# Where the gathers of events stand on GpSimd: one row ahead of the pairs' numbering, and the head's pick one mixing step later

## The chip, the cores and the metric

The kernel runs on one core of a Trainium2 chip. The metric is the device time of one execution in microseconds (us). An execution's time is compared with others by the median of several. Of the kernel before, three runs gave 818.03, 821.74 and 823.71 us.

## What is computed

One layer of a graph network on 6250 nodes of 256 values, with 100,000 edges (`src`, `dst`, and an angle `edge_weight`). Cut to what matters here:

```python
def rotations(x, theta, i, j):            # the edges, in their order
    mat = eye(256)
    for e in range(100000):               # an index past 255 reads row 255,
        ri, rj = mat[i[e]], mat[j[e]]     # and what it would write is dropped
        mat[i[e]] = cos(theta[e]) * ri - sin(theta[e]) * rj
        mat[j[e]] = sin(theta[e]) * ri + cos(theta[e]) * rj
    return x @ mat.T

def mix(f):                               # f: (6250, 256)
    query, key = f @ W_qk + b_qk
    lam = softmax(key, over the nodes).T @ (f @ W_v + b_v)
    return query @ batch_norm(lam)        # with gamma, beta

def ffn(x):                               # 8 experts of 512, the best 2 for each node
    w = softmax(top_k(x @ Wr + br, 2))
    return sum over e of w[e] * (gelu(x @ W1[e] + b1[e]) @ W2[e] + b2[e])

xn = layernorm(x)
x = x + rotations(xn, edge_weight, src, dst) + mix(xn)
x = x + ffn(layernorm(x))
```

The kernel must find, in the order of the edges, those that touch it (the edges come sorted by `dst`, so many of these stand at the head of the list), and turn them into a 256x256 matrix.

## The kernel before, in words

All five engines run one program each, written out by hand and linked by semaphores; nothing reorders it. An engine runs its instructions in the order of the code, so the place of a call is its place in the queue. Three threads of work meet in the first 200 us.

The mixing runs over 13 groups of nodes: first a tail of 106 rows, then 12 groups of 512 (`NG12` is 12). For one group ScalarE normalizes the rows (L978); TensorE transposes them into PSUM (`turn_in`, L2195, eight transposes); ScalarE copies them out (L1006); TensorE multiplies by the key weights (`keys`, L2204, eight matmuls of 128x512); VectorE takes the new running maxima (`maxima`, L1334 to L1344); ScalarE takes the exponentials (L1026); TensorE transposes these (`turn_exps`, L2215) and ScalarE copies them out (L1016); TensorE weighs the rows by them (`weigh`, L2225, sixteen matmuls); VectorE adds that to the running sum (`weighted_sum`, L1357), scaled by what the maxima changed. The next key product waits for the exponentials of the group before (`exp_done`), so the groups form a chain, and TensorE's parts of neighbouring groups are laid into each other. Each TensorE result is announced by a semaphore (`xT_psum`, `keys_psum`, `exT_psum`, `mix_psum`), raised by the last matmul of its part.

The edges are numbered beside it. VectorE counts the events (edges that touch the matrix) in the head of the list and in its rest, and finds for each of 42 columns of 128 slots in which block of the list its events lie (`block_of`). GpSimd then gathers these blocks, one indirect DMA per column: `gather_rest(b)` (L798) has 11 columns in each of three parts, from `erec_d` in DRAM (128 rows of 64 words), and `gather_head` (L804) nine columns from `hrec_d` (128 rows of 80 words). Each part has a semaphore, `ev0` to `ev2` and `ev3`. `erec_d` and `hrec_d` are written by SyncE; `gather_head` waits for `hrec_out`.

GpSimd also numbers the pairs (edges with two different rows below 256): L846 turns the running counts into numbers once VectorE has taken the totals (`PAIRS_READ`), L849 makes the pair records when ScalarE's sines are there. SyncE waits for the first of these and writes the block ends to `ends_d` (L563, four words of each partition), loads them again in one row for all partitions (L566), writes all counts to `incl_d` (L568), and then the pair records to `rec_d` (L572). ScalarE's search for the steps' places (L986) waits for the ends, and GpSimd's `gather_blocks` and `gather_pairs` (L764 to L787) for the search.

VectorE picks the events out of the gathered blocks, between its parts of the mixing. `pick_rest(b)` and `pick_head` (L1488 to L1493) are a mark, a comparison, a difference, a product and a sum each. `event_rows` (L1512 to L1533) makes the fields of all 42 columns from the picked words and needs all four picks. The end of VectorE's part of the mixing reads:

```python
mix_step(NG12 - 2)
...
pick_rest(2)
pick_head()
mix_step(NG12 - 1)
event_rows()
mix_step(NG12)
weighted_sum(NG12)
```

where `mix_step(q)` begins with the weighted sum of an earlier group and the sums of exponentials, and ends with the maxima of group q. After this VectorE, TensorE and GpSimd rank the events, compose the rotations into a matrix, apply it and run the experts. The gathers of the experts and their rows (L896, L909, L918) are GpSimd's too, but far behind.

Of the kernel before, what the change touches and what calls it, by code (L numbers as in the profile page):

```python
# [21 lines left out]
def gnn_layer(nc, x, src, dst, edge_weight, W_qk, b_qk, W_v, b_v, bn_gamma, bn_beta,  # L22
              gamma, beta, Wr, br, W1, b1, W2, b2, out):

    N, D = x.shape
    NE = src.shape[0]
    NX, _, H = W1.shape
    KB = D // P
    NT = (N + P - 1) // P
# [52 lines left out]
    with ctx:  # L82
# [298 lines left out]
        S = {}  # L381
# [33 lines left out]
        def settle(eng):  # L415

            eng.sem_inc(S["dve_settled"] if eng is nc.vector else S["pool_settled"], 1)
# [88 lines left out]
        NG12 = FULL // 4  # L506
# [136 lines left out]
        def _(pool):  # L643
# [152 lines left out]
            def gather_rest(b):  # L796
                for c in range(HC + b * RB, HC + (b + 1) * RB):
                    nc.gpsimd.indirect_dma_start(  # L798
                        out=events_r[:, c - HC, :], out_offset=None, in_=erec_d.rearrange("(b l) r -> b (l r)", l=BK),
                        in_offset=bass.IndirectOffsetOnAxis(ap=block_of[:, c:c + 1], axis=0)).then_inc(S[f"ev{b}"], 16)  # L800

            def gather_head():
                for c in range(HC):
                    nc.gpsimd.indirect_dma_start(  # L804
                        out=events_h[:, c, :], out_offset=None, in_=hrec_d.rearrange("(b l) r -> b (l r)", l=BK),
                        in_offset=bass.IndirectOffsetOnAxis(ap=block_of[:, c:c + 1], axis=0)).then_inc(S["ev3"], 16)
# [34 lines left out]
            pool.wait_ge(S["erec_out"], 48)  # L841
            pool.wait_ge(S["xn_ready"], 7)
            settle(pool)
            gather_rest(0)
            pool.wait_ge(S["edge_dve"], PAIRS_READ)
            link(TSp(inclc, inclc, sums3[0:EP, 0:1], 2.0, ALU.add, ALU.mult))  # L846
            pool.sem_inc(S["edge_pool"], 1)
            pool.wait_ge(S["sines"], 9)
            link(TTp(rec[:, :, 3], d_f, sine, ALU.mult))  # L849
            pool.sem_inc(S["edge_pool"], 1)  # L850
            gather_rest(1)
            gather_rest(2)
            pool.wait_ge(S["hrec_out"], 32)
            settle(pool)
            gather_head()
            pool.wait_ge(S["incl_out"], 48)
            nc.gpsimd.memset(a_cz, 0.0)
            gather_blocks()
# [427 lines left out]
        def _(dve):  # L1286
# [67 lines left out]
            def weighted_sum(q):  # L1354
                dve.wait_ge(S["mix_psum"], q + 1)
                for kb in range(KB):
                    last = STT(Pacc[:, kb, :], Pacc[:, kb, :], alpha2[:, kb:kb + 1], bank[6][:, kb * D:(kb + 1) * D],  # L1357
                               ALU.mult, ALU.add)
                last.then_inc(S["mix_acc"], 1)
            def mix_step(q):  # L1360

                if q > 0:
                    weighted_sum(q - 1)
                if q == 4:
                    number_blocks()
                sum_exps(q)
                if q + 1 <= NG12:
                    maxima(q + 1)
# [126 lines left out]
            def pick_rest(b):  # L1495

                at = slice(b * RB, (b + 1) * RB)
                dve.wait_ge(S[f"ev{b}"], 16 * RB)
                pick(RB, events_r[:, at, :].rearrange("p c (l w) -> p c l w", w=REC), REC, slots[:, HC + b * RB:HC + (b + 1) * RB], past_r, mask_r, picked_r, words_r[:, at, :])
                if b == 2:  # L1500
                    dve.sem_inc(S["edge_dve"], 1)

            def pick_head():

                dve.wait_ge(S["ev3"], 16 * HC)
                pick(HC, events_h.rearrange("p c (l w) -> p c l w", w=HREC), HREC, slots[:, 0:HC], past_h, mask_h, picked_h, words_h)
# [310 lines left out]
            last.then_inc(S["M_ready"], 1)  # L1817
            dve.wait_ge(S["xn_ready"], NG12 + 1)
            pick_rest(2)
            pick_head()  # L1820
            mix_step(NG12 - 1)
            event_rows()
            mix_step(NG12)
            weighted_sum(NG12)
# [828 lines left out]
```

## Time and profile before

| what | value |
|---|---|
| three runs: lowest, median, highest | 818.03, 821.74, 823.71 us |
| the profiled execution | 818.78 us |
| its span in the trace | 816.9 us |
| mean granted clock of TensorE | 0.908 |
| TensorE busy (matmuls) | 661.9 us, 81% of the span |
| TensorE weight loads | 556.2 us, 68% |
| VectorE busy | 507.5 us, 62% |
| ScalarE busy | 434.9 us, 53% |
| GpSimd busy | 405.2 us, 50% |

The span is the time from the first to the last recorded instruction of the profiled execution; the execution's own time has 1.9 us around it. Busy times of engines overlap, and a share of the span is a mean over stages with different limits. In the rows below PE is TensorE, ACT ScalarE, DVE VectorE, POOL GpSimd, and SPq the queue of DMA issues on SyncE. "R" in a row is any of the four large regions of SBUF in which the kernel keeps its tiles, "banks" the PSUM banks. A row of a timeline gives the start of a group of equal instructions, the time from its start to its end or of its work, and in square brackets the idle time of the engine ahead of it and what ended that. "remote" there, like "another core or an unknown queue" in the chain, means that the profile saw no instruction that released it; "issue" that the engine waited for nothing that the profile shows.

### The profile page before, as it was taken

Reading aid. Unit: us, or ns where it says so; the run is one execution under the profiler, and the core shown is the slowest. Engines: PE = TensorE matmul, PEld = TensorE weight load, DVE = VectorE, ACT = ScalarE, POOL = GpSimd, SP = SyncE. Lnnn points to the kernel's source line nnn. Section 1 sums busy time; section 2 is a strip of 40 time slices with the busy share of each in tenths; the row PEclk is TensorE's granted clock in tenths of the full one; section 3 lists DMA queues with packets and bytes.
Section 4 is the critical chain, followed back from the end, with each engine's and each line's share of the span. In section 5 each row is a group of like instructions: output and inputs, shape, how many; then the busy total and the mean of one; then the engine's idle time right before and its main releaser. Section 6 shows DMA issues by size and latency. Waiting matters only on the chain.

```text
span 816.9 us, 18085 instructions
## 1 busy us (share of the span) xinstructions
PE 661.9 (81%) x4055; PEld 556.2 (68%) x4056; DVE 507.5 (62%) x1933; ACT 434.9 (53%) x1218; POOL 405.2 (50%) x493
## 2 busy tenths in 40 slices
PE   6577998375448896723999899889997999999996
PEld 4355675253247774513888788779996999999995
DVE  5999485369967676853344343434445777777774
ACT  6357663238504167652554554546664666566653
POOL 7674337514503125661366566543225656666654
PEclk8789899785569999965999999999999999999999
DMA  6920006204540045544234333322222333333321
GB/s 189 235 77 8 14 12 135 25 11 147 177 142 1 1 133 184 164 150 114 92 112 124 111 101 107 105 84 70 66 67 72 104 102 109 98 97 105 102 94 61
DMA packets 60749, 79.72 MB, mean 98 GB/s; under 512 B 15719, under 2 KB 49381, under 8 KB 60319
## 3 DMA queue, kind: packets, MB, share of 16 engines
q1 hardware_dynamic: 45145, 43.27, 18.8%
q0 software_dynamic: 14976, 35.38, 13.6%
q10 hardware_dynamic: 576, 0.54, 0.2%
q14 instruction: 40, 0.33, 0.1%
q8 instruction: 12, 0.20, 0.1%
HBM read 47.53 MB, written 33.13 MB: 99 GB/s over the span
## 4 chain that ended last, share of the span: by engine, by line
PE 52%; DVE 21%; issue 9%; another core or an unknown queue 6%; DMA 5%; ACT 3%; SPq 2%; DVEq 1%; POOL 1%; ACTq 0%; POOLq 0%
PE banks L2597 18%; PE banks L2607 17%; PE banks L2225 3%; PE banks L2204 3%; PE banks L2588 2%; DMA first_d<-R,dest_now 2%; PE banks L2549 1%; DVE R L1993 1%; DVE R L1737 1%; DVE topi L2019 1%; DMA R<-send_d 1%; DVE R L1299 1%; PE banks L2215 1%; ACT R L978 1%
## 5 line engine op out<-in xcount | busy, mean ns | idle before, releaser
L2607 PE MATMUL banks<-R 128*128 x848 | 202.8, 382 | 13.9 <-ACT R L1261 13.9
L2597 PE MATMUL banks<-R 128*128 128x128 f32 x1696 | 211.2, 278 | 2.1 <-ACT R L1248 1.2
L1261 ACT ACTIVATE R<-banks,b1c 128x128 f32<-128x128 f32 x424 | 141.7, 368 | 122.3 <-PE banks L2597 86.8
L2597 PEld LDWEIGHTS banks<-R 128*128 128x128 f32 x1696 | 201.8, 195 | 3.3 <-issue 1.7
L2607 PEld LDWEIGHTS banks<-R 128*128 128x128 f32 x848 | 153.5, 191 | 33.1 <-issue 16.5
L896 POOL DMA_INDIRECT send_d<-R,slot_all x98 | 95.8, 978 | 57.6 <-issue 39.3
L2112 DVE COPY R<-R 128x1024 f32 x106 | 74.6, 704 | 76.2 <-issue 41.2
L1248 ACT ACTIVATE R<-banks,bet_c,gam_c 128x128 f32<-128x128 f32 x212 | 85.5, 457 | 63.9 <-PE banks L2588 59.2
L909 POOL DMA_INDIRECT first_d<-R,dest_now x54 | 63.0, 1166 | 113.9 <-DVE R L2117 102.6
L909 POOL DMA_INDIRECT out_dram<-R,dest_now x52 | 63.9, 1229 | 32.1 <-issue 26.6
L918 POOL DMA_INDIRECT R<-first_d,get_now x52 | 54.0, 1038 | 50.9 <-DVE get_now L2094 28.3
L2117 DVE TENSOR_TENSOR R<-banks,R 128x256 f32<-128x256 f32 x54 | 22.9, 424 | 75.4 <-PE banks L2607 41.1
L2225 PE MATMUL banks<-R 128*128 128x256 f32 (+1 forms) x196 | 53.2, 432 | 19.0 <-issue 9.9
L2225 PEld LDWEIGHTS banks<-R 128*128 128x128 f32 (+1 forms) x196 | 42.0, 220 | 27.5 <-issue 17.2
L2588 PE MATMUL banks<-ident,R 128*128 128x128 f32 x212 | 42.3, 282 | 15.0 <-DMA R<-send_d 14.9
L2549 PE MATMUL banks<-comb,R 128*128 128x274 f32 (+1 forms) x196 | 53.4, 402 | 0.0
L2204 PE MATMUL banks<-R 128*128 128x512 f32 (+1 forms) x104 | 51.0, 639 | 0.6 <-ACT R L1006 0.6
L2588 PEld LDWEIGHTS banks<-ident,R 128*128 128x128 f32 x212 | 29.7, 145 | 28.4 <-DMA R<-send_d 11.7
L1260 ACT ACTIVATE R<-R 128x256 f32 x106 | 43.9, 414 | 2.7 <-DVE R L2137 2.7
L2106 DVE TENSOR_SCALAR R<-R 128x256 f32<-128x256 f32 x106 | 43.1, 406 | 0.0
L2549 PEld LDWEIGHTS banks<-comb,R 128*128 128x128 f32 (+1 forms) x196 | 34.6, 194 | 9.6 <-issue 0.5
L798 POOL DMA_INDIRECT R<-erec_d,R x33 | 34.1, 1033 | 11.5 <-issue 9.4
(543 smaller groups left out, 990.3 us busy)
## 6 DMA issues: line engine op xcount, KB each, us to landing
R<-send_d SPq DMA_DIRECT2D x106, 131.0 KB
R<-in_L_ffn_W_dram SPq DMA_DIRECT2D x16, 512.0 KB
R<-in_x_dram SPq DMA_DIRECT2D x14, 512.0 KB, 4.9
R<-in_x_dram SPq DMA_DIRECT2D x5, 1024.0 KB, 11.1
send_d<-zrow SPq DMA_DIRECT2D x14, 131.0 KB, 5.1
send_d<-R,slot_all POOLq DMA_INDIRECT x98
erec_d<-R SPq DMA_DIRECT2D x1, 1400.0 KB
rec_d<-R SPq DMA_DIRECT2D x1, 1400.0 KB
```

The costliest lines, as they stand in the source:

```text
L896: nc.gpsimd.indirect_dma_start(out=send_d, out_offset=bass.IndirectOffsetOnAxis(ap=slot_all[0:r, t, c:c + 1], axis=0), in_=row_all[0:r, t, ...
L909: nc.gpsimd.indirect_dma_start(out=into, out_offset=bass.IndirectOffsetOnAxis(ap=dest_now[b][:, :], axis=0), in_=yb[b], in_offset=None, bo ...
L918: nc.gpsimd.indirect_dma_start(out=firsts[b], out_offset=None, in_=first_d, in_offset=bass.IndirectOffsetOnAxis(ap=get_now[b][:, :], axis= ...
L1248: last = nc.scalar.activation(xmT[b][:, kb * P:(kb + 1) * P], bank[b][:, kb * P:(kb + 1) * P], ACT.Identity, bias=bet_c[:, kb:kb + 1], sca ...
L1261: last = nc.scalar.activation(hT[b][:, c, :], bank[2 + 2 * b + c // 2][:, (c % 2) * P:(c % 2 + 1) * P], ACT.Gelu, bias=b1c[:, bass.ds(e, 1 ...
L2112: nc.vector.tensor_copy(w1c[b].rearrange("p k h -> p (k h)"), w1s[:, bass.ds(e, 1), :, :].rearrange("p a k h -> p (a k h)"))\
L2204: last = mm(bank[2 + db][:, 0:W], wk[:, kb, db * P:(db + 1) * P], xnT[:, kb, bass.ds(tile_at(q) * P, W)], start=(kb == 0), stop=(kb == KB ...
L2225: last = mm(bank[6][:, kb * D:(kb + 1) * D], exT[0:r, t, kb * P:(kb + 1) * P], xng[b][0:r, t, :], start=(t == 0), stop=(t == nt - 1))
L2549: last = mm(into, xnT[:, kb, at:at + r], comb[:, kb, :], start=False, stop=(kb == KB - 1))
L2588: last = tr(bank[b][:, kb * P:(kb + 1) * P], xm[b][:, kb * P:(kb + 1) * P], ident[:, :])
L2597: last = mm(bank[2 + 2 * b + c // 2][:, (c % 2) * P:(c % 2 + 1) * P], w1c[b][:, kb, c * P:(c + 1) * P], xmT[b][:, kb * P:(kb + 1) * P], st ...
L2607: last = mm(bank[6 + b][:, 0:D], hT[b][:, c, :], w2s[:, bass.ds(e, 1), c, :].rearrange("p a h -> p (a h)"), start=(c == 0), stop=(c == H / ...
```

## The change

On GpSimd `gather_rest(1)`, `gather_rest(2)`, the wait for `hrec_out` and `gather_head` move ahead of the pairs' numbering: all 42 gathers stand in one row, and L846 and L849 (L850 and L853 in the changed kernel) behind them. On VectorE `pick_head` moves behind `mix_step(NG12 - 1)`, so that it stands directly ahead of `event_rows`. No instruction is added or dropped among these, and SyncE's, ScalarE's and TensorE's programs are as they were.

```diff
--- before.py
+++ after.py
@@ -841,18 +841,17 @@
             pool.wait_ge(S["erec_out"], 48)
             pool.wait_ge(S["xn_ready"], 7)
             settle(pool)
-            gather_rest(0)
+            for b in range(3):
+                gather_rest(b)
+            pool.wait_ge(S["hrec_out"], 32)
+            settle(pool)
+            gather_head()
             pool.wait_ge(S["edge_dve"], PAIRS_READ)
             link(TSp(inclc, inclc, sums3[0:EP, 0:1], 2.0, ALU.add, ALU.mult))
             pool.sem_inc(S["edge_pool"], 1)
             pool.wait_ge(S["sines"], 9)
             link(TTp(rec[:, :, 3], d_f, sine, ALU.mult))
             pool.sem_inc(S["edge_pool"], 1)
-            gather_rest(1)
-            gather_rest(2)
-            pool.wait_ge(S["hrec_out"], 32)
-            settle(pool)
-            gather_head()
             pool.wait_ge(S["incl_out"], 48)
             nc.gpsimd.memset(a_cz, 0.0)
             gather_blocks()
@@ -1817,8 +1816,8 @@
             last.then_inc(S["M_ready"], 1)
             dve.wait_ge(S["xn_ready"], NG12 + 1)
             pick_rest(2)
+            mix_step(NG12 - 1)
             pick_head()
-            mix_step(NG12 - 1)
             event_rows()
             mix_step(NG12)
             weighted_sum(NG12)
```

On GpSimd, from the last multiplication of the edges' preparation on, there stood before (R are regions of SBUF, `erec_d` and `hrec_d` the records of all and of the head's edges in DRAM, `s_` marks a semaphore):

```order
L798 DMA R<-erec_d,R 128x64 [waits s_pool,s_xn_ready,s_edge_dve,s_erec_out]
L798 DMA R<-erec_d,R 128x64 x10
L846 TENSOR_SCALAR R<-R,sums 125x800 [waits s_edge_dve]
L849 TENSOR_TENSOR R<-R 125x800 [waits s_pool,s_sines]
L798 DMA R<-erec_d,R 128x64 [waits s_pool]
L798 DMA R<-erec_d,R 128x64 x21
L804 DMA R<-hrec_d,R 128x80 [waits s_hrec_out]
L804 DMA R<-hrec_d,R 128x80 x8
L857 MEMSET R 128x3 [waits s_incl_out]
```

and in the same place stands now:

```order
L798 DMA R<-erec_d,R 128x64 [waits s_pool,s_xn_ready,s_edge_dve,s_erec_out]
L798 DMA R<-erec_d,R 128x64 x32
L804 DMA R<-hrec_d,R 128x80 [waits s_hrec_out]
L804 DMA R<-hrec_d,R 128x80 x8
L850 TENSOR_SCALAR R<-R,sums 125x800 [waits s_edge_dve]
L853 TENSOR_TENSOR R<-R 125x800 [waits s_pool,s_sines]
L856 MEMSET R 128x3 [waits s_pool,s_incl_out]
```

The numbering, with its waits for VectorE's totals and the sines, has moved behind 31 gathers and behind the wait for the head's records.

On VectorE, from the end of the third pick of the rest to the maxima of the last group but one, there stood before (`grp_m` is a group's maxima, `ssum` the running sum of exponentials):

```order
L1493 TENSOR_REDUCE R<-R 128x44 [waits s_dve_own]
L1488 MEMSET R 128x9 [waits s_dve_own,s_ev3]
L1489 TENSOR_TENSOR R<-R 128x9x16 [waits s_dve_own]
L1490 TENSOR_TENSOR R<-R 128x144 [waits s_dve_own]
L1491 TENSOR_TENSOR R<-R 128x720 [waits s_dve_own]
L1493 TENSOR_REDUCE R<-R 128x45 [waits s_dve_own]
L1357 SCALAR_TENSOR_TENSOR R<-R,alpha,banks 128x256 [waits s_mix_psum,s_dve_own]
L1357 SCALAR_TENSOR_TENSOR R<-R,alpha,banks 128x256
L1348 SCALAR_TENSOR_TENSOR ssum<-ssum,alpha 128x2 [waits s_exp_done]
L1350 SCALAR_TENSOR_TENSOR ssum<-ssum,gsum 128x2 [waits s_dve]
L1351 SCALAR_TENSOR_TENSOR alpha<-alpha 128x2
L1334 TENSOR_REDUCE grp_m<-banks 128x1 [waits s_keys_psum,s_dve]
```

and now, from the end of these maxima to `event_rows`:

```order
L1342 SCALAR_TENSOR_TENSOR ebias<-ebias,bk_c 128x2 [waits s_dve]
L1343 SCALAR_TENSOR_TENSOR run_m<-new_m 128x2
L1487 MEMSET R 128x9 [waits s_ev3]
L1488 TENSOR_TENSOR R<-R 128x9x16 [waits s_dve_own]
L1489 TENSOR_TENSOR R<-R 128x144 [waits s_dve_own]
L1490 TENSOR_TENSOR R<-R 128x720 [waits s_dve_own]
L1492 TENSOR_REDUCE R<-R 128x45 [waits s_dve_own]
L1511 TENSOR_SCALAR R<-R 128x9 [waits s_dve_own]
```

The five instructions of the head's pick have passed a weighted sum and the maxima of one group, and the wait for the head's gathers (`s_ev3`) with them; VectorE's line numbers are one lower in the changed kernel.

## Rows read from the trace of the kernel before

**Rows 1.** Chain of waits from 121 to 162 us, shares of that stretch by line.

```profile
by line: another core or an unknown queue 69.8%; issue 12.8%; ACT R L978 7.8%; ACT R L1026 6.5%; ACT R L1006 4.5%; ACT R L1016 3.8%; ACT alpha L1024 0.7%; ACTq L413 0.0%
```

**Rows 2.** Timeline of TensorE: start, us, line, operation, count, idle time before and its releaser.

```profile
81.50 6.38 PE L2225 MATMUL banks<-R 128*128 128x256 f32 x16 [5.56 <-issue]
...
107.22 3.60 PE L2204 MATMUL banks<-R 128*128 128x512 f32 x8
...
116.53 3.60 PE L2204 MATMUL banks<-R 128*128 128x512 f32 x8
...
119.97 1.04 PE L2195 MATMUL banks<-ident,R 128*128 128x128 f32 x8
...
125.17 3.60 PE L2204 MATMUL banks<-R 128*128 128x512 f32 x8
...
137.76 5.29 PE L2204 MATMUL banks<-R 128*128 128x512 f32 x8
...
144.94 1.09 PE L2195 MATMUL banks<-ident,R 128*128 128x128 f32 x8 [1.88 <-ACT R L978]
...
165.57 5.23 PE L2204 MATMUL banks<-R 128*128 128x512 f32 x8
...
177.48 3.69 PE L2225 MATMUL banks<-R 128*128 128x256 f32 x16 [1.91 <-DVE R L1357]
```

**Rows 3.** Timeline of ScalarE, same columns.

```profile
87.92 2.08 ACT L978 ACTIVATE R<-R,nmr,rstd 128x256 f32<-128x256 f32 x4 [4.07 <-issue]
...
121.04 1.09 ACT L1006 ACTIVATE R<-banks 128x512 f32<-128x512 f32 x2 [2.15 <-issue]
...
161.24 1.08 ACT L1006 ACTIVATE R<-banks 128x512 f32<-128x512 f32 x2 [10.96 <-remote]
...
176.58 0.71 ACT L986 ACTIVATE R<-R,sought 128x500 bf16<-128x500 f32 x1
```

**Rows 4.** Timeline of VectorE, same columns.

```profile
157.02 1.29 DVE L1334 TENSOR_REDUCE grp_m<-banks 128x1 f32<-128x512 f32 x2 [12.93 <-issue]
...
162.77 0.07 DVE L1488 MEMSET R<- 128x9 f32 x1 [0.19 <-DVE R L1493]
...
166.12 0.87 DVE L1357 SCALAR_TENSOR_TENSOR R<-R,alpha,banks 128x256 f32<-128x256 f32 x2
...
176.47 0.87 DVE L1357 SCALAR_TENSOR_TENSOR R<-R,alpha,banks 128x256 f32<-128x256 f32 x2 [0.16 <-DVE bad L1533]
...
181.29 0.87 DVE L1357 SCALAR_TENSOR_TENSOR R<-R,alpha,banks 128x256 f32<-128x256 f32 x2 [3.62 <-PE banks L2225]
```

**Rows 5.** Timeline of GpSimd, same columns.

```profile
76.17 1.15 POOL L798 DMA_INDIRECT R<-erec_d,R  x1 [1.23 <-DVE R L1437]
...
88.92 0.94 POOL L798 DMA_INDIRECT R<-erec_d,R  x1 [0.30 <-issue]
...
113.13 0.93 POOL L846 TENSOR_SCALAR R<-R,sums 125x800 f32<-125x800 f32 x1 [23.26 <-DVE sums L1473]
...
114.24 1.90 POOL L849 TENSOR_TENSOR R<-R 125x800 f32<-125x800 f32 x1 [0.18 <-POOL R L846]
...
116.93 0.99 POOL L798 DMA_INDIRECT R<-erec_d,R  x1 [0.79 <-POOL R L849]
...
157.09 0.94 POOL L804 DMA_INDIRECT R<-hrec_d,R  x1 [0.30 <-issue]
```

**Rows 6.** DMA issues on the SyncE queue, same columns.

```profile
119.19 0.31 SPq L558 DMA_DIRECT2D hrec_d<-R  x1
...
119.84 1.69 SPq L563 DMA_DIRECT2D ends_d<-R  x2
...
128.35 0.35 SPq L566 DMA_DIRECT2D R<-ends_d  x1
```

**Rows 7.** The gathers’ DMA queue, 78:90 then 142:162: packets, MB, share of 16 engines.

```profile
q0 software_dynamic: 320, 0.33, 12.3%
...
q0 software_dynamic: 448, 0.53, 25.2%
```

## What the change is predicted to do

> **What bounds the kernel now.** I read the chain of waits first, then the timelines of TensorE, ScalarE, VectorE and GpSimd between 60 and 200 us, then SyncE's DMA issues and the gathers' queue. Over the whole span TensorE is the busiest engine, but the change touches only the mixing stage and what follows it, so the question is which wait ends last there. Between 121 and 162 us the chain goes for 69.8% of 41 us, 28.6 us, to waits whose releaser the profile cannot name [rows 1].
>
> TensorE shows what such a wait is. The key products of one mixing step (L2204, eight matmuls) start at 107.22, 116.53 and 125.17 us: steps of 9.31 and 8.64 us, with TensorE nearly without a gap. The next two start at 137.76 and 165.57: steps of 12.59 and 27.81 us [rows 2]. In the long step TensorE's transposes at 144.94 end by their row at 146.03, and ScalarE's copy of them out of PSUM, which needs nothing else, starts at 161.24, after an idle time of 10.96 us [rows 2, 3]. The key products of 137.76 end by their row at 143.05, and VectorE's maxima start at 157.02 [rows 2, 4]. So results of TensorE reach the others up to 15 us after the end of their rows, and all wait in a ring: the next product needs the exponentials, these need the maxima.
>
> What runs just then is the row of 31 gathers on GpSimd, from 116.93 to 158.03 [rows 5], and in its first part SyncE's writes of the head's events, block ends, numbers and pair records [rows 6]. Before that the releases are prompt. The product of 81.50 ends at 87.88 and ScalarE's next row starts at 87.92, with the first 11 gathers (76.17 to 89.86) in flight and SyncE silent; the transposes of 119.97 end at 121.01, and the copy starts at 121.04, four gathers into the second row [rows 2, 3, 5]. The gathers themselves suffer too. Half of their queue's records are the 4-byte increments, which take almost nothing: the 160 data packets of 78 to 90 us took 12.3% of 16 times 12 us, 0.15 us each; the 224 of 142 to 162 took 25.2% of 16 times 20 us, 0.36 us each, though nothing else is on that queue [rows 7]. I read this as one disturbed stretch: it starts when SyncE's small writes (ends_d, four words a partition, from 119.84) meet the gathers, and lasts until the last gather has landed.
>
> **The change part by part.** (a) GpSimd's numbering of pairs (L846, L849) moves behind the gathers. Before, it ended the idle 23.26 us at 113.13, and 31 gathers followed from 116.93 [rows 5]. Now 33 gathers run from 76.17 at 1.25 us each (88.92 less 76.17 over ten), to 117.4. The head's nine then wait for hrec_d, which SyncE issues at 119.19 because VectorE's head factors end there [rows 6]; neither side of that changes. No row shows its landing; the bounds are the issue itself (119.5) and the 8.51 us that SyncE spent from the issue of ends_d to the next load behind it [rows 6], hence 119.5 to 128. I take 122, near the lower end, as it is one write in long rows, not two of single words. The nine need 11.3 us, to 133. In sum the gathers end 25 us earlier. Nothing is added: 42 gathers as before, and two instructions that took 0.93 and 1.90 us.
>
> (b) The numbering runs at 133 in place of 113.13, 20 us later, and SyncE's three writes behind it move with it: ends_d from 119.84 to 134, the load of the ends from 128.35 to about 142.5, the records to about 152. Queued behind SyncE's wait for the numbers are only these and, much later, the weights. The first reader is ScalarE's search, at 176.58 before [rows 3]; 20 us earlier is 156.6, 14 us after the load is issued. So this costs nothing, and its cover is those 14 us.
>
> (c) The mixing steps. If the disturbed stretch goes, two steps of 9.31 follow the products of 125.17, and the last key products start at 143.79 in place of 165.57: 21.78 us gained. The picks lie in VectorE's gaps: their gathers have landed 10 us or more before each.
>
> (d) The tail. From the last key products (165.57) to the end of the last weighted sum (181.29 and 0.87) it took 16.59 us [rows 2, 4]. Two things change in it. The product took 5.23 us, after idle time on TensorE, in place of 3.60 [rows 2]; without the idle time it gains 1.63. And the head's pick, which filled 162.77 to 166.12 before the last maxima [rows 4], now stands behind them, in front of event_rows and of the weighted sum (176.47) that the last product of TensorE waits for: TensorE's 1.91 us of idle time at 177.48 are named as VectorE's [rows 2, 4]. Nothing hides the pick there, so its 3.35 us count in full. The tail becomes 16.59 - 1.63 + 3.35 = 18.31 us, and ends at 143.79 + 18.31 = 162.10 in place of 182.16: 20.06 us earlier. What follows (ranks, composites, experts) hangs on this end and moves as a whole: GpSimd's search and fields start from ScalarE's search, which moves along.
>
> (e) What stays of the disturbance. SyncE's writes of (b) now fall on the last two or three steps, without gathers beside them, and 22 gathers fall on the steps between 90 and 117, without writes. No row shows either for long. The bounds are nothing (the prompt releases of 87.92 and 121.04) and the whole 21.78 us. I take 3.28 us, the loss of the step 125.17 to 137.76 (12.59 less 9.31): it is the step in which the writes were under way, and the loss is near the lower end, to which the rows with only one of the two kinds of traffic are nearer.
>
> Sum: 818.78 us (the profiled execution; its span is 816.9, and 1.9 lies around it) - 20.06 + 3.28 = 802.0. The median of the three runs, 821.74, is 2.96 above the profiled execution, so I put half of that, 1.5, on this and on every time below: 803.5.
>
> **The rivals.** First: the late releases are not the overlap's. Either the gathers make them wherever they stand, and the 31 that now stand between 90 and 133 cost the same 21.78 us there; or they belong to TensorE and its receivers, and stay where they are. Both give 818.78 + 3.35 for the pick + 1.5 = 823.6. For it speaks that the worst step ran when SyncE had nothing in flight but gathers were [rows 2, 6, 7]; against it the 11 gathers of 76.17 to 89.86 with prompt releases and short packets [rows 2, 3, 5, 7], though few results of TensorE fall into that time. A rule points the same way. The Trainium skill, SBUF — State Buffer, section "Who interferes with whom", says that a DMA never contends with a compute engine and that TensorE and ScalarE never wait on anyone for a port. By that rule the gathers cannot be what holds TensorE back, moving them returns nothing, and the time is the 823.6 just worked out; the trace shows 10.96 us of such waiting beside the gathers, so I leave it within this rival's chance.
>
> Second, the slower end: both kinds of traffic delay TensorE's results, each by itself. The place is TensorE's increments for ScalarE and VectorE: those of the steps between 90 and 133 wait behind the gathers, which keeps the 21.78 us, and those of the last two steps behind SyncE's writes, at 3.28 us each. That gives 818.78 + 3.35 + 6.56 + 1.5 = 830.2. It decides once the copies after the transposes start more than 3.69 us late in every step: only the weighing product (3.69) can stand in for them, as two rows of transposes, the key products and it (2 x 1.04 + 3.60 + 3.69 = 9.37) already fill a step of 9.31 [rows 2]. For it speaks that VectorE's wait at 157.02 ended with no write in flight; against it, again 87.92 and 121.04 [rows 3, 4].
>
> Third, the numbering becomes the late one: ScalarE's search waits for the ends, and the one-hot rows queued behind it wait too. It decides if SyncE's load of the ends lands after 156.6, so 14 us later than I put its issue; each further microsecond then costs one. Ten more would give 803.5 + 10 = 813.5.
>
> **How the numbers follow.** The forecast has 0.64 (its own range 796 to 812), the first rival 0.21, the second 0.12, the third 0.03. About 1%, 8 us, is what a measurement here can tell from no change: under 812.1 is faster, over 828.5 slower. Faster takes the forecast, 0.64, same the first and third, 0.24, slower the second, 0.12. The range starts at 796: no disturbance left and the pick hidden after all, 818.78 - 20.06 - 3.35 + 1.5 = 796.9, less a little. It ends at 826, above the first rival's 823.6; the second stays outside.
>
> **What would show it.** Right: 33 gathers in one row on GpSimd from 76 us, the head's after about 122, L850 at about 133; key products that start 9 to 10 us apart up to about 145; no unnamed wait of ScalarE over 4 us; VectorE's last pick between the last maxima and event_rows, with TensorE idle some 5 us before its last weighing product; the last weighted sum ending at 162 to 166. Wrong: unnamed waits that moved to 90 to 120 with the gathers (first rival), that also stand at 134 to 150 (second), or a search of ScalarE that waits for the load of the ends (third).

## The result, and the profile after

The changed kernel takes 831.3 us (median of 16 runs, 825.12 to 836.28) where the kernel before takes 823.28 (16 runs). The ratio is 1.0109, with a 95% interval of 1.0079 to 1.0138: slower by 1.1%. The prediction was 803.5 us, faster by 2%. Ratios, here and below, leave out runs more than 1.5% above the fastest run of the same kernel (by this rule three of the 16 of before here; the medians alone give 1.0097).

In the profiled executions the span went from 816.9 to 827.3 us, 10.4 more. Of these, 0.98 stand ahead of the stage (the sixth key products start at 72.45 in place of 71.47), 4.31 in the seven mixing steps up to the last key products (98.41 us from start to start in place of 94.10), 4.19 in the tail from there to the end of the last weighted sum (20.78 in place of 16.59), and 0.92 behind it.

The timeline of TensorE in the changed kernel, answering to [rows 2] (start, us, line, operation, count, idle time before and its releaser; line numbers are one lower than before):

```profile
72.45 3.60 PE L2203 MATMUL banks<-R 128*128 128x512 f32 x8
...
82.49 5.95 PE L2224 MATMUL banks<-R 128*128 128x256 f32 x16 [5.57 <-issue]
88.27 1.04 PE L2214 MATMUL banks<-ident,R 128*128 128x128 f32 x8
89.15 3.60 PE L2203 MATMUL banks<-R 128*128 128x512 f32 x8
92.58 1.04 PE L2194 MATMUL banks<-ident,R 128*128 128x128 f32 x8
93.80 3.72 PE L2224 MATMUL banks<-R 128*128 128x256 f32 x16 [0.19 <-issue]
123.94 1.97 PE L2214 MATMUL banks<-ident,R 128*128 128x128 f32 x8 [26.42 <-ACT R L1025]
...
144.79 3.60 PE L2203 MATMUL banks<-R 128*128 128x512 f32 x8
...
153.43 3.60 PE L2203 MATMUL banks<-R 128*128 128x512 f32 x8
...
162.22 3.60 PE L2203 MATMUL banks<-R 128*128 128x512 f32 x8
...
170.86 3.60 PE L2203 MATMUL banks<-R 128*128 128x512 f32 x8
...
184.55 6.10 PE L2224 MATMUL banks<-R 128*128 128x256 f32 x16 [5.31 <-DVE R L1356]
```

Up to 97 us TensorE runs as before; then it stands still for 26.42 us. Behind that the key products start 9.78 and 9.31 us apart, and from 144.79 on 8.64 to 8.79, as they should. The last product waits 5.31 us for VectorE and then takes 6.10 us.

ScalarE and VectorE show what TensorE waited for. First ScalarE's timeline, answering to [rows 3], then VectorE's, answering to [rows 4]:

```profile
88.47 2.08 ACT L977 ACTIVATE R<-R,nmr,rstd 128x256 f32<-128x256 f32 x4 [3.63 <-PE banks L2224]
92.67 1.09 ACT L1015 ACTIVATE R<-banks 128x512 f32<-128x512 f32 x2 [2.12 <-remote]
121.37 1.08 ACT L1005 ACTIVATE R<-banks 128x512 f32<-128x512 f32 x2 [27.62 <-remote]
...
180.25 0.71 ACT L985 ACTIVATE R<-R,sought 128x500 bf16<-128x500 f32 x1
```

```profile
88.47 0.87 DVE L1356 SCALAR_TENSOR_TENSOR R<-R,alpha,banks 128x256 f32<-128x256 f32 x2 [6.55 <-PE banks L2224]
...
103.23 1.29 DVE L1333 TENSOR_REDUCE grp_m<-banks 128x1 f32<-128x512 f32 x2 [13.55 <-remote]
...
123.69 0.87 DVE L1356 SCALAR_TENSOR_TENSOR R<-R,alpha,banks 128x256 f32<-128x256 f32 x2 [15.29 <-remote]
...
176.54 0.07 DVE L1487 MEMSET R<- 128x9 f32 x1
...
179.91 0.17 DVE L1511 TENSOR_SCALAR R<-R 128x9 f32<-128x9 f32 x1
...
183.53 0.87 DVE L1356 SCALAR_TENSOR_TENSOR R<-R,alpha,banks 128x256 f32<-128x256 f32 x2 [0.16 <-DVE bad L1532]
```

The transposes of 92.58 end by their row at 93.62, and ScalarE's copy of them, which needs nothing else, starts at 121.37, after 27.62 us. The key products of 89.15 end by their row at 92.75, and VectorE's maxima start at 103.23; the weighing product of 93.80 ends at 97.52, and its sum starts at 123.69. These are the waits without a releaser of before, now in one piece that begins 30 us earlier. The head's pick stands in the tail as forecast: 176.54 to 179.91, 3.37 us.

In the timeline of GpSimd, answering to [rows 5], and in SyncE's issues, answering to [rows 6], the reason why everything behind came late can be followed:

```profile
77.16 1.15 POOL L798 DMA_INDIRECT R<-erec_d,R  x1 [1.23 <-DVE R L1436]
...
118.22 0.94 POOL L798 DMA_INDIRECT R<-erec_d,R  x1 [0.30 <-issue]
148.04 0.94 POOL L804 DMA_INDIRECT R<-hrec_d,R  x1 [28.88 <-DMA hrec_d<-R]
...
160.34 0.94 POOL L804 DMA_INDIRECT R<-hrec_d,R  x1 [0.30 <-issue]
161.32 0.94 POOL L850 TENSOR_SCALAR R<-R,sums 125x800 f32<-125x800 f32 x1
162.44 2.78 POOL L853 TENSOR_TENSOR R<-R 125x800 f32<-125x800 f32 x1 [0.18 <-POOL R L850]
```

```profile
145.47 0.31 SPq L558 DMA_DIRECT2D hrec_d<-R  x1
...
162.34 1.69 SPq L563 DMA_DIRECT2D ends_d<-R  x2
170.13 0.35 SPq L566 DMA_DIRECT2D R<-ends_d  x1
```

The 33 gathers run from 77.16 to 119.16, as forecast. But VectorE makes the head's factors between two of its mixing steps, and these stood still, so SyncE issued the head's records at 145.47 in place of 119.19, and the numbering ran at 161.32. From 70 us up to that issue SyncE issued nothing, and from 70 to 120 us the gathers' queue alone moved anything, so the late results need none of SyncE's writes.

The chain of waits from 88 to 122 us says the same in a line, where [rows 1] had 69.8% of 41 us:

```profile
by line: another core or an unknown queue 87.3%; ACT R L977 4.7%; ACT R L1015 3.2%; issue 3.0%; PE banks L2224 1.9%; ACT R L1005 1.8%
```

87.3% of 34 us is 29.7 us, against 28.6 before. The last of those waits ends at 121.35, 2.2 us after the row of gathers has ended on GpSimd.

### The profile page after: what moved, and what is told of

It reads as the page before. It is cut to its first block, busy times and chain, and to the rows that moved or that the text cites. A ratio compares the mean times of both kernels' runs of the same rounds, so it can differ in the third digit from the quotient of the medians.

```text
span 827.3 us, 18084 instructions
## 1 busy us (share of the span) xinstructions
PE 655.8 (79%) x4055; PEld 554.8 (67%) x4056; DVE 506.6 (61%) x1933; ACT 435.7 (53%) x1218; POOL 405.4 (49%) x493
## 4 chain that ended last, share of the span: by engine, by line
PE 53%; DVE 19%; issue 10%; DMA 6%; another core or an unknown queue 6%; SPq 2%; DVEq 1%; ACT 1%; POOL 1%; ACTq 0%; POOLq 0%
PE banks L2596 18%; PE banks L2606 17%; PE banks L2224 4%; PE banks L2203 3%; PE banks L2587 2%; PE banks L2548 2%; DMA first_d<-R,dest_now 2%; DMA R<-in_x_dram 2%; DMA R<-send_d 1%; DVE R L1992 1%; DVE R L1736 1%; PE banks L2214 1%; DVE R L1298 1%; DVE R L1751 1%
## 5 line engine op out<-in xcount | busy, mean ns | idle before, releaser
L2203 PE MATMUL banks<-R 128*128 128x512 f32 (+1 forms) x104 | 47.6, 602 | 0.6 <-ACT R L1005 0.6
L2214 PE MATMUL banks<-ident,R 128*128 128x128 f32 (+1 forms) x98 | 15.2, 303 | 35.1 <-ACT R L1025 35.1
```

Of the source, the lines that this page charges most:

```text
L2203: last = mm(bank[2 + db][:, 0:W], wk[:, kb, db * P:(db + 1) * P], xnT[:, kb, bass.ds(tile_at(q) * P, W)], start=(kb == 0), stop=(kb == KB ...
```

## The experiments

The theory after the result, A: an unbroken row of many gathers on GpSimd holds TensorE's results back, wherever it stands. Rivals: TensorE and its receivers are late by themselves, without the gathers (B); each gather costs a fixed time, however far apart (C); SyncE's writes beside the gathers are needed for it, as I had predicted.

The kernels ran in four groups of four, each beside the kernel before on the same chip; its median was 823.37, 830.66, 823.1 and 831.2 us in the four groups, each on another chip, and ratios are to the runs of the same group. In five kernels (eleven gathers, half the words, plain DMAs, rows in order, half the rows) the events are not those of the input, and what follows the mixing takes another time too: with the rows in order, below, the span is 837.2 us against the changed kernel's 827.3, with the same mixing stage. So of these kernels only the stage is compared.

**The parts apart.** The first kernel leaves out VectorE's edit, the second GpSimd's:

```diff
 # e1_gathers_only, against the changed kernel
-            mix_step(NG12 - 1)
             pick_head()
+            mix_step(NG12 - 1)
 # e2_pick_only, against the kernel before
-            pick_head()
             mix_step(NG12 - 1)
+            pick_head()
```

> GpSimd's part of the change alone; the head's pick stays where it was before. Theory A (a long unbroken row of gathers holds TensorE's results back, wherever the row stands; the pick costs its 3.35 us in the tail): the unnamed wait of some 27 us on ScalarE stays at 93 to 121 us, and the time is 2 to 3 us under the changed kernel, 828 to 829.5. Rival (the pick in the tail is the whole loss): the wait may stay, but the time is that of before, 823.

> The head's pick alone is moved, GpSimd as before. Theory A: the late results stand at 125 to 161 us as before, and the pick counts in full behind them, 823.3 + 3.35 = 826.6. Rival (the stall before it covers the pick, or TensorE's slower products do): 823 to 824.

The gathers alone: 828.37 us, ratio 1.0067 (1.0033 to 1.01), with a wait of 26.2 us on ScalarE. The time is the one expected, 2.9 us under the changed kernel. The pick alone: 829.32, ratio 1.0082 (1.004 to 1.0124), 6 us over before in place of 3.35; its interval begins just at the expected 3.3. The profiled run of this kernel, at 835.14 us the slowest of its ten, shows why it says little: its seven steps take 102.95 us where those of before take 94.10, with GpSimd's order the same. So the size of the disturbance can differ by 9 us between profiled runs with one order on GpSimd, and the pick's price can't be read from this time.

**Fewer gathers, and the same gathers further apart.**

```diff
 # e3_eleven, against the changed kernel
-            for b in range(3):
-                gather_rest(b)
+            gather_rest(0)
...
-                dve.wait_ge(S[f"ev{b}"], 16 * RB)
-                pick(RB, events_r[:, at, :]
+                dve.wait_ge(S["ev0"], 16 * RB)
+                pick(RB, events_r[:, 0:RB, :]
 # e4_spaced, against the changed kernel, in the loop of gather_rest
+                    link(nc.gpsimd.memset(events_h[:, :, :], 0.0))
```

`link` makes the next instruction wait for the memset.

> The changed kernel without the second and third part of the rest's gathers (22 of 33): the picks of these parts read the first part's blocks, so the rotation matrix is not that of the input. Theory A: with 11 gathers in a row and later nine no result of TensorE comes more than 4 us late, the key products start 8.6 to 9.4 us apart from 80 us on, and the time falls by most of 27.6 us, to 802 to 808. Rival B (the late results belong to TensorE and its receivers, not to the gathers): an unnamed wait of over 15 us stays near 93, and the time is 828 to 832.

> The changed kernel with a memset of GpSimd behind each of the 33 gathers of the rest (its target is the head's event tile, which the gathers behind fill anew), so that they stand about 2.2 us apart in place of 1.25 and end near 150 us. Theory A, in the form that the density of the row is what matters: no result over 4 us late; the head's pick then waits for its gathers until about 163, and the time is 810 to 820. Rival C (every gather costs TensorE's results a fixed time, however far apart): the unnamed waits come to 25 us or more in sum, spread over 90 to 150, and the time is 830 or more.

With 11 gathers the stage is undisturbed but for one wait of 1.9 us: the seven steps take 70.13 us (the whole time, 810.75 us, lies over the 802 to 808 expected, with another rotation in it). With all 33, a gather every 1.95 us, there is no unnamed wait on ScalarE or VectorE at all, and the seven steps take 70.37 us. That kernel runs in 813.21 us, ratio 0.9887 (0.9805 to 0.9969). B and C fall: the gathers do it, and at this distance they don't. The timeline of GpSimd in the spaced kernel, and the row of TensorE where the gain goes that is left over:

```profile
81.70 0.95 POOL L798 DMA_INDIRECT R<-erec_d,R  x1 [0.27 <-POOL R L801]
82.66 0.72 POOL L801 MEMSET R<- 128x720 f32 x1
83.65 0.95 POOL L798 DMA_INDIRECT R<-erec_d,R  x1 [0.27 <-POOL R L801]
...
146.54 0.95 POOL L805 DMA_INDIRECT R<-hrec_d,R  x1 [0.82 <-POOL R L801]
...
157.42 0.95 POOL L805 DMA_INDIRECT R<-hrec_d,R  x1 [0.30 <-issue]
```

```profile
143.23 3.60 PE L2204 MATMUL banks<-R 128*128 128x512 f32 x8
...
169.44 6.55 PE L2225 MATMUL banks<-R 128*128 128x256 f32 x16 [9.73 <-DVE R L1357]
```

The last key products start at 143.23, which is what I had forecast for the changed kernel (143.79). But the head's gathers now end at 158.37, VectorE's last pick waits for them, and TensorE's last product waits 9.73 us for VectorE.

**What it is in a gather.** Three kernels keep the row unbroken and take something away: half the words of each row, the scattered reading, half the rows. A fourth has plain DMAs. The edits are cut here: the first and the third also clear the target once ahead of the row, and the second fills `idx` there.

```diff
 # e5_half_rows: blocks of 8 records, 32 words
-out=events_r[:, c - HC, :], in_=erec_d.rearrange("(b l) r -> b (l r)", l=BK)
+out=events_r[:, c - HC, 0:BK * REC // 2], in_=erec_d.rearrange("(b l) r -> b (l r)", l=BK // 2)
 # e10_rows_in_order: idx holds 0 to 127
-in_offset=bass.IndirectOffsetOnAxis(ap=block_of[:, c:c + 1], axis=0)
+in_offset=bass.IndirectOffsetOnAxis(ap=idx[:, 0, 0:1], axis=0)
 # e11_half_the_rows
-out=events_r[:, c - HC, :], ... ap=block_of[:, c:c + 1]
+out=events_r[0:P // 2, c - HC, :], ... ap=block_of[0:P // 2, c:c + 1]
 # e8_direct
-nc.gpsimd.indirect_dma_start(out=events_r[:, c - HC, :], ...)
+nc.gpsimd.dma_start(out=events_r[:, c - HC, :], in_=erec_d[0:P * BK, :].rearrange("(b l) r -> b (l r)", l=BK))
```

> The changed kernel with 32 words in place of 64 fetched by each of the 33 gathers of the rest (blocks of half the length are read, so the events are not those of the input), in the same unbroken row; GpSimd clears their target once ahead of them, some 2 us. Theory A1 (the number of gathers, or of rows they ask for, in a stretch of time is what holds TensorE back): an unnamed wait of 20 us or more stays, and the time is 829 to 834. Theory A2 (the bytes do it): the waits come to under 14 us, half of 27.6, and the time is under 817.

> The changed kernel, with the same index column for all 33 gathers of the rest: the blocks 0 to 127 in order, so the events are not those of the input. Theory A3 (the indexed DMA itself holds TensorE's results back, whatever it reads): an unnamed wait of 20 us or more near 93 as in the changed kernel, and a time at or over that of before. Rival (the scattered reading from DRAM does it): no late results, and a time 1 to 3% under before, as with the plain DMAs.

> The changed kernel with 64 in place of 128 rows in each of the 33 gathers of the rest (the events of the slots 64 to 127 of each column are left out); the target is cleared once ahead, some 2 us. If the number of gathers issued in a stretch counts: an unnamed wait of 20 us or more stays near 93, a time at or over that of before. If the rows they ask for count: waits under 14 us in sum, and a time under before.

> The changed kernel with a plain DMA from GpSimd of 128 rows of 64 words in place of each of the 33 gathers of the rest (the first 128 blocks each time, so the events are not those of the input): the same bytes and rows into the same place, without the reading of indices. If it is a row of GpSimd's DMAs of any kind that holds TensorE back: an unnamed wait of 20 us or more near 93, 829 to 834. If it is the indexed reading: no late results, 800 to 808.

The waits of ScalarE from 76 to 170 us (line, releaser: us in total, times, the longest), first with rows read in order, then with half the rows:

```profile
ACT R L1006 <- remote: 27.0, 1, 27.0
```

```profile
ACT R L1006 <- remote: 29.7, 1, 29.7
```

Both keep the whole of it, 27.0 and 29.7 us. With half the words it stands in two pieces, of which the profile puts one down to "issue", although the transposes that the copy waits for end at 90.09 by their row:

```profile
110.02 1.09 ACT L1006 ACTIVATE R<-banks 128x512 f32<-128x512 f32 x2 [22.04 <-issue]
...
122.01 2.07 ACT L978 ACTIVATE R<-R,nmr,rstd 128x256 f32<-128x256 f32 x4 [9.48 <-remote]
```

The seven steps take 98.08, 99.87 and 101.69 us, where the changed kernel's take 98.41 (whole times 838.6, 841.25 and 843.99). So halving the bytes or the rows asked for takes nothing away, nor does reading them in order. With plain DMAs, on the other hand, no unnamed wait is left on either engine, and the seven steps take 71.51 us (whole time 817.59, over the 800 to 808 expected), though GpSimd issues them more than twice as close. The rows of GpSimd and, below, of ScalarE:

```profile
77.21 17.56 POOL L798 DMA_DIRECT2D R<-erec_d  x33 [0.92 <-DVE R L1435]
```

```profile
89.59 2.07 ACT L976 ACTIVATE R<-R,nmr,rstd 128x256 f32<-128x256 f32 x4 [4.45 <-PE banks L2223]
...
94.78 1.08 ACT L1004 ACTIVATE R<-banks 128x512 f32<-128x512 f32 x2 [2.15 <-PE banks L2193]
```

33 in 17.56 us is one every 0.53 us, and they move the same bytes from and to the same places as the kernel with the rows in order. This row is over at 94.77, so only the results of 89 to 95 us fall into it; they are taken within 0.1 us. The changed kernel's first late results, of 89.31 and 92.75, stand no further behind the start of its row (12 and 16 us; here 12 to 18). It is the indexed DMA, and how many of them stand close together.

**How close is too close, and whether the time or the stop counts.** The spaced kernel does two things: it makes time between gathers, and no gather stands ready behind another, as each waits for a memset. The following kernels shorten the one and take the other away.

```diff
 # in the loop of gather_rest, against the changed kernel
 # e6_short_gap
+                    link(nc.gpsimd.memset(events_h[:, 0:4, :], 0.0))
 # e13_tiny_waited
+                    link(nc.gpsimd.memset(events_h[:, 0:1, 0:1], 0.0))
 # e15_gap_unwaited: four, at addresses of their own, no wait between
+                    clear = nc.gpsimd.memset(events_h[:, at // 80, at % 80:at % 80 + 1], 0.0)
```

> As the spaced kernel, with a shorter memset of GpSimd behind each gather (4 of the 9 columns): a gather about every 1.55 us in place of 1.25 (changed kernel) or 1.95 (spaced kernel). If the limit lies under that rate, no late results, the rest's gathers end near 129 us and the head's near 142, and the time falls under the spaced kernel's 813.2 by most of the 9.7 us that its TensorE waited for the head's pick: 803 to 806. If the limit lies between the two rates, late results come back in part: unnamed waits of 5 to 20 us from about 95 us on, and the time is 813 to 825.

> The changed kernel with a memset of one word in each partition behind each gather of the rest, and a wait for it: a gather about every 1.3 us in place of 1.25. If the rate is what counts: an unnamed wait of 15 us or more stays near 93, and the time is at or over that of before. If the stop of GpSimd between two gathers is what counts: no result over 4 us late, the rest's gathers end near 121, and the time is that of the kernel with the short gap or a little less, 0.972 to 0.985 of before.

> The changed kernel with four memsets of one word in each partition behind each gather, at addresses of their own and without a wait between: a gather about every 1.5 to 1.7 us, and no stop. If the rate counts: no result over 4 us late, as with the short gap, 0.972 to 0.985 of before. If the stop counts: an unnamed wait of 15 us or more near 93 in spite of the gap, at or over before.

From the timelines of GpSimd (start to start of gathers, without those that took longer), of TensorE (sixth to thirteenth key products) and the waits of ScalarE:

| kernel | a gather every | stop between | seven steps | longest unnamed wait of ScalarE | time to before (95%) |
|---|---|---|---|---|---|
| before | 1.25 us, 11 and then 31 | no | 94.10 us | 11.0 us | 1 |
| changed | 1.25, 33 and then 9 | no | 98.41 | 27.6 | 1.0109 (1.0079 to 1.0138) |
| four tiny memsets, no wait | 1.30 | no | 83.77 | 6.9 | 0.9847 (0.9791 to 0.9903) |
| one tiny memset, waited for | 1.33 | yes | 90.78 | 8.3 | 0.9981 (0.9943 to 1.0019) |
| short gap | 1.60 | yes | 71.34 | 4.3 | 0.9744 (0.9684 to 0.9804) |
| spaced | 1.95 | yes | 70.37 | none | 0.9887 (0.9805 to 0.9969) |

The stop alone is not enough: with it and 1.33 us late results stay, if smaller than the 15 us I had expected on ScalarE (8.3 there, 13.0 on VectorE). My expectation for the kernel without the stop missed in its own premise, as the four memsets made a gap of 0.05 us and not of 0.3; at 1.30 us it has late results too (6.9 us on ScalarE, 10.8 on VectorE), but smaller ones than the kernel at 1.33, and all its runs are faster than all of that kernel's. So between these two the rate alone does not decide, and why is open.

With a memset that is waited for, the limit lies between 1.33 and 1.60 us a gather. No kernel has 1.60 us without a stop, so that the time between gathers does it, and not time and stop together, is argued and not shown. The short gap's 809.48 us lies over the 803 to 806 that I had given for no late results.

What came just before counts as well. The one wait of 4.3 us left with the short gap stands at 141.75 to 146.03, while the head's nine gathers, which have no gap, follow on the 33. The same nine, behind a pause of 27 to 30 us, leave no unnamed wait in the changed kernel, in that with 11 gathers or in that with plain DMAs.

**An order that uses it.** Five more kernels vary where the numbering and the pick stand, with gaps:

```diff
 # e7_gaps_early_numbers: short gap; numbering ahead of the last 11 and the head's gathers
 # e9_gaps_pick_early: short gap behind the last 22 only, the head's pick where it was before
 # e12_before_with_gaps: the kernel before, short gap behind the last 22 only
 # e14_tiny_waited_pick_early: e13 with the head's pick where it was before
 # e16_short_gap_pick_early: e6 with the head's pick where it was before
```

> The short gaps, and the numbering put back ahead of the last 11 gathers of the rest and of the head's. If the short gap is enough: as the kernel with the short gap or 1 to 4 us less, 800 to 805, as ScalarE's search no longer waits for the ends that SyncE loads (10.75 us of idle time in the spaced kernel). If SyncE's writes beside gathers delayed TensorE after all, as I had it in the prediction: unnamed waits of 3 us or more behind 120 us, and no gain over the kernel with the short gap.

> The short gap behind the last 22 gathers of the rest only (the first 11 dense, as they always stood), and the head's pick back ahead of the last but one mixing step. The gathers should end near 137 us, so that the pick fits into VectorE's waits ahead of maxima near 147. If density is the cause and the first 11 are harmless as before: no unnamed wait over 4 us, the last product of TensorE waits 2 to 3 us for VectorE in place of 5.3, and the time is 2 to 5 us under the kernel with the short gap everywhere, a ratio to before of 0.965 to 0.985 (by how large the late results of before are on that chip). Rival: the dense first 11 leave TensorE's results of 88 to 93 us late, and the gain is lost again.

> The kernel before, nothing moved, with the short gap behind the last 22 gathers of the rest. If density is the cause: no unnamed wait over 4 us between 120 and 160, but the gathers now end near 165 and VectorE's picks wait for them, ahead of the last two maxima: the time is near that of before, a ratio of 0.985 to 1.005, and only the changed order with the gap gains. If the late results stay in spite of the gap (SyncE's writes beside the gathers make them, as I had it): unnamed waits of 10 us or more, ratio 1.00 to 1.02.

> The same with the head's pick back ahead of the last but one mixing step. If the stop counts: the gathers end near 134, the pick is hidden in VectorE's waits, and the time is 3 to 6 us under that of the kernel with the tiny memset and the late pick, 0.965 to 0.98 of before. If the rate counts: late results as with the late pick, at or over before.

> The kernel with the short gap (0.38 us of memset and a wait) behind all 33 gathers, and the head's pick back ahead of the last but one mixing step. No late results; the head's gathers end near 144, so the pick stands ahead of maxima that could start at 147 and delays them by 2 to 4 us, but the last product of TensorE waits some 3 us less for VectorE and runs at its shorter time: within 3 us of the kernel with the short gap and the late pick, 0.97 to 0.985 of before.

With the numbering early: 810.87 us, 0.9775 (0.9715 to 0.9834), no gain over the short gap alone (809.48): the head's gathers end 5 us later, and TensorE's last product waits 8.78 us. SyncE's writes stood beside gathers again, and no result came late there; the one wait of 3.5 us ends at 145 us, beside the head's dense nine and 13 us after the last of these writes was issued; the short gap alone has such a wait there without them.

With the first 11 dense: 807.83 us, 0.982 (0.9779 to 0.9861). The rival came true in part: results that end at 89 to 94 us by their rows come late, ScalarE waits 3.0 and 6.8 us, up to 101.37, and the seven steps take 79.02 us; the pick's return gives some of that back. The gathers beside these waits already came every 1.60 us, behind the 11 dense ones.

The kernel before with gaps has no unnamed wait, and is slower: 827.55, ratio 1.0061 (1.003 to 1.0091), just outside what I had given. The row of TensorE says where the gain went:

```profile
151.03 3.60 PE L2206 MATMUL banks<-R 128*128 128x512 f32 x8
174.89 5.67 PE L2227 MATMUL banks<-R 128*128 128x256 f32 x16 [20.26 <-DVE R L1359]
```

Its last gathers end at 167.3 us, VectorE's picks stand ahead of the last maxima and wait for them, and TensorE waits 20.26 us. With the tiny memset and the pick early the late results stay, as with the pick late. Its ten runs have a median of 826.27 us, 0.994 of before; the ratio of 0.9832 (0.9762 to 0.9901) comes from its three fastest alone, so no gain is shown. The short gap with the pick early takes 809.93, 0.9747 (0.9699 to 0.9795): the same as with the pick late. It was not free of late results, as I had expected: ScalarE waits 5.7 us up to 146.79, beside the head's dense nine. Both of these beat before by 2.5%, in groups in which before was at 831. In the groups where it was at 823 the spaced kernel gained 1.1%, at 813.21 us, and the one with the first 11 dense 1.8%, at 807.83. These two and the short gap never ran in one group, so which version is best is not decided.

## Why the prediction was wrong

**The reading of the disturbance failed, and with it steps (c) and (e).** I had read "one disturbed stretch: it starts when SyncE's small writes meet the gathers", and from this that the two steps behind 125.17 would run at 9.31 us once these were parted. The late results belong to the gathers alone. Where these were only 11, or came every 1.60 us or more from the first one on, or were plain DMAs, the last key products start at 142.5 to 144.3 us, so the 21.78 us were there to be had, but not by moving the row. In the sum it is the term of (e), what stays of the disturbance, that was mis-sized: 3.28 us, where the seven steps of the changed kernel lie 28.0 us above the undisturbed 70.37. The span came out 27.18 us over the forecast one, 800.12: 22.81 in these steps, 2.47 in the tail, 0.98 ahead and 0.92 behind. I argued from the first 11 gathers, which had run beside prompt releases. They were too few: in the changed kernel the result of 88.45 is taken at 88.47, just ahead of the tenth gather, and the next one, of 89.31, at 92.67, though ScalarE is free from 90.55. And [rows 2] show that TensorE gave almost no results in that time, as I wrote in the first rival without drawing the conclusion.

**Step (a)** was right in the row of 33, which ends at 119.16 (117.4 forecast, 0.99 of which is a later start), and wrong in that "neither side changes" of the wait for the head's records: VectorE's factors stand behind mixing steps that came late, and the records were issued 26 us later. Where nothing is late, they land at 121.3 to 121.6, by the first head's gather of the kernels with 11 gathers and with plain DMAs; I had taken 122.

**Step (b)** stands as far as it goes: the numbering came at 161.32 in place of the 133 forecast, for the same reason, and ScalarE's search started at 180.25 behind a copy, not behind the ends. So the later numbering did not hold it up, as forecast.

**Step (d)**: the pick costs 3.37 us in the tail (3.35 forecast), and the key products returned to 3.60 us. What I left out is that TensorE's last product, behind a wait of 5.31 us, takes 6.10 us at a mean granted clock of 0.60, most of it at the lower level of 1.2 GHz, where before it took 3.69 at 1.00 (2.4 GHz), behind a wait of 1.91: 2.41 us more. 3.37 - 1.63 + 2.41 is 4.15, the tail's 4.19.

**Step (e)**, its other half: SyncE's writes cost the steps nothing. They are issued from 145.47 to 172.49, beside key products 8.64 to 8.79 us apart.

**The rivals.** The first had the mechanism, "the gathers make them wherever they stand", at a chance of 0.21; its price was too low, as the stall was longer (28.0 us over the undisturbed 70.4 for seven steps, before 23.7) and the tail lost 4.19 in place of 3.35. That the longer row made the longer stall is not shown: with only the pick moved, and GpSimd's order of before, it was 32.6. The second gave 830.2, next to the measured time, by luck, as its mechanism is not there: the late results stood beside gathers alone, and none beside SyncE's writes.

**The rule.** The Trainium skill, SBUF — State Buffer, section "Who interferes with whom", says that a DMA never contends with a compute engine. The plain DMAs agree with it: the same bytes as with the rows in order, twice as close, and no unnamed wait. The indexed ones differ from it: they delay TensorE's results by up to 27.6 us. As the data are the same, I take it that they disturb something else than the data's way, but no run shows what. The time that I had worked out beside this rule was 823.6.

**What stays open** is what in an indexed DMA does it, and whether TensorE's matmuls themselves or only the news of their end come late. The Trainium skill, Perfetto Trace Analysis, section "Summary: the profiler window per engine type", says that TensorE's row ends at an estimate and leaves out the semaphore's way; the rows here can't tell the two apart. The other way round nothing is late: TensorE's product of 93.80 starts 0.04 us behind the end of ScalarE's copy of 92.67, in the middle of the row. Nor do instructions that come late explain it: from 88 to 126 us the trace of the changed kernel has no packet on the queues that load instructions, and the waits end at 121.37 and 123.69 without one.

## What to carry to other kernels

A wait without a releaser that ends when a row of GpSimd's indexed DMAs ends is best tried by thinning that row, before anything is moved: here a memset of 0.38 us behind each gather, waited for, turned the changed order from a ratio of 1.011 to before into one of 0.974, in a group in which before was at 831. When two kinds of traffic stand beside a stall, ask of the stretch that seems to acquit one of them whether it was long enough, and whether there was anything in it to be delayed. And a gap only pays where the consumers can wait: the same gap behind the last 22 gathers in the old order lost 0.6%.

## What the runs showed of the hardware

Indexed DMAs from GpSimd at one every 1.25 us delayed TensorE's results, as ScalarE saw them, by up to 27.6 us in the changed kernel, beginning beside the tenth of the row there and behind the sixth of the second row in the kernel before; at 1.30 to 1.33 us ScalarE still waited up to 8.3 us. A row at one every 1.60 to 1.95 us from its start, or 33 plain DMAs at one every 0.53 us, left the seven steps at 70.0 to 71.5 us. With half the words or half the rows in each they took 101.69 and 99.87, and an indexed DMA of 64 rows took GpSimd 0.91 us where one of 128 took 0.94 or 0.95. The kernel before, with such a stall in it, had medians from 823.1 to 831.2 us in the four groups of runs, on four chips, while the four kernels with a gap of at least 0.38 us of memset behind each of the 33 gathers stayed between 809.5 and 813.2 in three of them.
